# A bank of its own for the ranks, and a new order of TensorE's pieces, in a dispatch stage

**Profiler page.** How to read it: one execution, slowest core, us unless ns; L and a number is a source line. 1 busy time by engine, 2 the same in 40 slices (tenths; PEclk the granted TensorE clock), 3 DMA queues, 4 the chain that set the end, 5 groups by cost and what they waited for, 6 DMA issues and landing times.

```text
span 489.6 us, 7581 instructions
## 1 busy us (share of the span) xinstructions
PE 448.2 (92%) x2184; PEld 289.8 (59%) x2184; DVE 360.3 (74%) x849; ACT 355.7 (73%) x557; POOL 298.6 (61%) x261
## 2 busy tenths in 40 slices
PE   8997999999999988888889898869999999999982
PEld 5332444443333333345666676659999999999731
DVE  5888999999999999999988975624333433555246
ACT  3989999999999999954655566346666666566437
POOL 4763778877787778772776667704555455655430
PEclk9998999999999999999999999979999999999998
DMA  8031336673434343200111111131222222222095
GB/s 270 12 109 63 88 90 202 214 252 117 147 128 146 132 154 132 90 2 7 50 50 50 45 47 54 49 94 55 66 68 81 72 61 59 63 63 60 15 349 162
DMA packets 41192, 48.55 MB, mean 99 GB/s; under 512 B 5616, under 2 KB 25266, under 8 KB 41152
## 3 DMA queue, kind: packets, MB, share of 16 engines
q1 hardware_dynamic: 35792, 39.07, 24.5%
q0 software_dynamic: 5216, 8.70, 5.7%
q10 hardware_dynamic: 144, 0.31, 0.3%
HBM read 19.17 MB, written 29.11 MB: 99 GB/s over the span
## 4 chain that ended last, share of the span: by engine, by line
PE 42%; DVE 36%; ACT 8%; issue 7%; POOL 3%; DMA 3%; SPq 0%; DVEq 0%; ACTq 0%; POOLq 0%
PE routed_ph L1461 13%; PE routed_po L1474 13%; DVE memory_y_raw L760 10%; DVE memory_prod L751 9%; PE memory_nsum L608 4%; DVE memory_feat L736 3%; PE dispatch_sph L959 3%; ACT finish_xo L1675 2%; PE routed_px L1449 2%; POOL table_scratch L1153 2%; PE memory_ph L592 1%; POOL memory_feat L491 1%; PE memory_pk L531 1%; ACT memory_feat L379 1%; DVE memory_query L731 1%
## 5 line engine op out<-in xcount | busy, mean ns | idle before, releaser
L491 POOL TENSOR_TENSOR memory_feat<-memory_feat,memory_p_tok 128x1024 f32<-128x1024 f32 x64 | 121.6, 1924 | 35.7 <-ACT memory_feat L386 31.6
L608 PE MATMUL memory_nsum<-memory_feat,tri 128*128 128x512 f32 x256 | 116.4, 597 | 5.8 <-ACT memory_last_rows L399 3.3
L1437 POOL DMA_INDIRECT pick_scratch<-routed_ob,routed_xg x71 | 71.8, 1011 | 73.0 <-DVE routed_ob L1558 59.6
L608 PEld LDWEIGHTS memory_nsum<-memory_feat,tri 128*128 128x128 f32 x256 | 47.2, 190 | 63.9 <-issue 60.3
L1153 POOL DMA_INDIRECT table_scratch<-dispatch_xrow,dispatch_slot x64 | 62.3, 973 | 30.9 <-issue 15.3
L1558 DVE TENSOR_SCALAR routed_ob<-routed_po,routed_xg 128x128 f32<-128x128 f32 x71 | 22.6, 348 | 72.8 <-PE routed_po L1474 72.8
L1507 ACT ACTIVATE routed_rel<-routed_ph 128x512 f32<-128x512 f32 x71 | 42.3, 597 | 46.2 <-PE routed_ph L1461 46.2
L1461 PE MATMUL routed_ph<-routed_xs,routed_w1c 128*128 128x256 f32 (+1 forms) x368 | 72.5, 341 | 0.0
L1474 PE MATMUL routed_po<-routed_w2c,routed_hid 128*128 128x128 f32 x568 | 71.1, 275 | 0.5 <-ACT routed_hid L1516 0.5
L751 DVE TENSOR_TENSOR memory_prod<-memory_nsum,memory_query 128x1024 f32<-128x1024 f32 x58 | 68.4, 1217 | 1.3 <-PE memory_nsum L608 1.3
L1474 PEld LDWEIGHTS routed_po<-routed_w2c,routed_hid 128*128 128x128 f32 x568 | 67.0, 192 | 0.8 <-ACT routed_hid L1516 0.7
(11 more groups left out here) (189 smaller groups left out, 646.3 us busy)
## 6 DMA issues: line engine op xcount, KB each, us to landing
table_scratch<-memory_blank SPq DMA_DIRECT2D x68, 260.0 KB, 2.6
finish_pick<-pick_scratch SPq DMA_DIRECT2D x16, 256.0 KB, 5.4
routed_xg<-table_scratch SPq DMA_DIRECT2D x25, 130.0 KB, 2.2
w<-w_up SPq DMA_DIRECT2D x9, 256.0 KB, 2.7
w<-w_down SPq DMA_DIRECT2D x9, 256.0 KB, 3.1
x_tok<-x SPq DMA_DIRECT2D x4, 512.0 KB, 3.7
out<-finish_xo SPq DMA_DIRECT2D x7, 256.0 KB, 2.3
routed_xg<-table_scratch SPq DMA_DIRECT2D x21, 65.0 KB, 1.9
```

Of the source, the lines that this page charges most:

```text
L491: nc.gpsimd.tensor_tensor(v, v, pv, ALU.mult).then_inc(wfeat_done, 1)
L608: last = nc.tensor.matmul(nsum[:, o:o + 512], tri[:], feat[:, i % U, h, q * 512:(q + 1) * 512], start=True, stop=True)
L1437: nc.gpsimd.indirect_dma_start(out=pick_dram, in_=ob[:, u, h, :], in_offset=None, out_offset=bass.IndirectOffsetOnAxis(ap=xg[:, t % XU, h, ...
```

**Old kernel.**

| what | us |
|---|---|
| time, median of 3 (lowest, highest) | 493.22 (491.83, 495.79) |
| the profiled execution's own time | 491.47 |
| its span | 489.6 |
| PE busy | 448.2 (92%) |
| DVE busy | 360.3 (74%) |
| ACT busy | 355.7 (73%) |
| POOL busy | 298.6 (61%) |

**Reference program.**

```python
x = layernorm(x + attn(x, ...))                 # attn ends in silu(y) @ W_out
...
flat = x.reshape(T, D)                          # T = 4096, D = 128
logits = flat @ router_w.T                      # E = 8
probs = softmax(logits); topk_p, topk_i = top_k(probs, 2)
topk_w = topk_p / topk_p.sum(-1, keepdims=True)
out = sum over e of mlp(flat, w_fc[e], w_proj[e]) * combine[:, e:e + 1]
out = out + mlp(flat, shared_fc, shared_proj)   # mlp = square(relu(x @ w_fc.T)) @ w_proj.T
x = layernorm(x + out)
```

**Change tried.** The ranks of groups 1 to 7 and the total are written to a PSUM bank of their own (`prank`, in place of an unused one); group 0 keeps the bank that it shares with the logits. The semaphores that `route` and `rank` wait for follow from that. On TensorE, `down(g - 1, 0)` moves from behind `route(g + 1)` to between `turn_x(g + 1)` and `up(g, 1)`, and `turn_y(g + 3)` moves from behind `up(g, 3)` to right behind `rank(g + 1)`. ScalarE's copies `keep_y` and one `silu` move forward with them. The seventh scatter of group 0 also waits for the ranks of group 1.

```diff
--- before.py
+++ after.py
@@ -842,10 +842,10 @@
         pb = ps("pb")
         sph = [ps(f"sph{i}") for i in range(2)]
         spo = ps("spo")
-        ps("unused")
+        prank = ps("prank")
         px = ps("px")
         plr = ps("plr")
-        pl, pr = plr[:, 0:GT * E], plr[:, GT * E:2 * GT * E + E]
+        pl, p_total = plr[:, 0:GT * E], prank[:, GT * E:GT * E + E]
         shared_in = sem("shared_in")
         experts_in = sem("experts_in")
         chain = sem("chain")
@@ -883,6 +883,9 @@
         def group(g):
             return slice(g * GT, (g + 1) * GT)
 
+        def pr(g):
+            return prank[:, 0:GT * E] if g else plr[:, GT * E:2 * GT * E]
+
         def sync(sp, e):
             arrived = shared_in if e == E else experts_in
             sp.dma_start(w1[:, e], w_up[:, e]).then_inc(arrived, 16)
@@ -923,7 +926,8 @@
             def route(g):
                 pe.wait_ge(xT_kept, g + 1)
                 if g:
-                    pe.wait_ge(slot_done, g)
+                    pe.wait_ge(log_kept, g)
+                    pe.wait_ge(slot_done, 1)
                 else:
                     pe.wait_ge(mem.q_kept, NT // 2)
                 for t in range(GT):
@@ -934,20 +938,23 @@
             def rank(g):
                 pe.wait_ge(sel_done, g + 1)
                 pe.wait_ge(seen_done, g + 1)
-                pe.wait_ge(log_kept, g + 1)
+                if g:
+                    pe.wait_ge(slot_done, g)
+                else:
+                    pe.wait_ge(log_kept, 1)
                 sv = sel[:, g % 2].rearrange("p t e -> p (t e)")
-                nc.tensor.matmul(pr[:, 0:GT * E], tri_r[:], sv, start=True, stop=False)
+                nc.tensor.matmul(pr(g), tri_r[:], sv, start=True, stop=False)
                 for t in range(GT - 1):
-                    nc.tensor.matmul(pr[:, (t + 1) * E:GT * E], ones_r[:],
+                    nc.tensor.matmul(pr(g)[:, (t + 1) * E:], ones_r[:],
                                      sel[:, g % 2, t:t + 1, :].broadcast_to([P, GT - 1 - t, E]), start=False, stop=False)
-                nc.tensor.matmul(pr[:, 0:GT * E], ones_r[:],
+                nc.tensor.matmul(pr(g), ones_r[:],
                                  seen[:, g % 2].unsqueeze(1).broadcast_to([P, GT, E]), start=False, stop=True
                                  ).then_inc(rank_done, 1)
 
             def total():
                 pe.wait_ge(seen_done, NG + 1)
                 pe.wait_ge(slot_done, NG)
-                nc.tensor.matmul(pr[:, GT * E:], ones_r[:], seen[:, NG % 2], start=True, stop=True).then_inc(total_done, 1)
+                nc.tensor.matmul(p_total, ones_r[:], seen[:, NG % 2], start=True, stop=True).then_inc(total_done, 1)
 
             def up(g, q):
                 n = g * FC + q
@@ -1006,8 +1013,8 @@
                 up(1, 2)
                 down(0, 2)
                 rank(2)
+                turn_y(4)
                 up(1, 3)
-                turn_y(4)
                 down(0, 3)
                 for g in range(2, NG):
                     if g + 2 < NG:
@@ -1015,20 +1022,20 @@
                     up(g, 0)
                     if g + 1 < NG:
                         turn_x(g + 1)
+                    down(g - 1, 0)
                     up(g, 1)
                     if g + 1 < NG:
                         route(g + 1)
-                    down(g - 1, 0)
                     down(g - 1, 1)
                     if g + 1 < NG:
                         rank(g + 1)
                     else:
                         total()
+                    if g + 3 < NG:
+                        turn_y(g + 3)
                     up(g, 2)
                     down(g - 1, 2)
                     up(g, 3)
-                    if g + 3 < NG:
-                        turn_y(g + 3)
                     down(g - 1, 3)
                 for t in range(GT):
                     down(NG - 1, t)
@@ -1116,21 +1123,25 @@
                     if g == 0:
                         second_row(1)
                     if 1 < g < NG - 1:
+                        if g == 4:
+                            silu(7)
                         slope(g + 1)
                         weigh(g + 1)
+                        if g + 3 < NG:
+                            keep_y(g + 3)
                     relu(g, 2)
                     square(g, 2)
                     if g < 2:
                         slope(g + 1)
                         weigh(g + 1)
-                    elif g == 4:
-                        silu(7)
+                    if g == 1:
+                        keep_y(4)
                     relu(g, 3)
                     square(g, 3)
-                    if g == 2:
+                    if g == 0:
+                        keep_y(3)
+                    elif g == 2:
                         silu(6)
-                    if g + 3 < NG:
-                        keep_y(g + 3)
             return tail, rest
 
         def gpsimd(pool):
@@ -1150,6 +1161,8 @@
                     n = g * GT + t
                     for r in range(2):
                         pool.wait_ge(hid_done if r else up_done, g * FC + t + 1)
+                        if n == GT - 1 and r == 0:
+                            pool.wait_ge(rank_done, 2)
                         nc.gpsimd.indirect_dma_start(
                             out=table, in_=xrow[:, r, n, :], in_offset=None,
                             out_offset=bass.IndirectOffsetOnAxis(ap=slot[:, r, n:n + 1], axis=0)
@@ -1248,7 +1261,7 @@
 
             def place(g):
                 dve.wait_ge(rank_done, g + 1)
-                link(nc.vector.tensor_tensor(base[:], pr[:, 0:GT * E].rearrange("p (t e) -> p t e", e=E),
+                link(nc.vector.tensor_tensor(base[:], pr(g).rearrange("p (t e) -> p t e", e=E),
                                              off[:].unsqueeze(1).broadcast_to([P, GT, E]), ALU.add))
                 link(nc.vector.tensor_tensor(hit[:], base[:].unsqueeze(1).broadcast_to([P, 2, GT, E]), hot[:, g % 2],
                                              ALU.mult))
@@ -1262,7 +1275,7 @@
 
             def table_of_tiles():
                 dve.wait_ge(total_done, 1)
-                n_e = pr[:, GT * E:]
+                n_e = p_total
                 link(nc.vector.tensor_tensor(fills[:], n_e.unsqueeze(2).broadcast_to([P, E, MOST]),
                                              steps[:, 0].unsqueeze(1).broadcast_to([P, E, MOST]), ALU.is_ge))
                 link(nc.vector.tensor_reduce(whole[:, 0], fills[:], AX.X, ALU.add))
```

**Predicted.** It took the loop from one group's router logits to the next, through VectorE and TensorE, as the bound; +1.8 for groups 3 and 7 and +0.1 each for 4 and 6 gave +2.0, partly hidden: 494.8 us, range 490.5 to 498.5.

**After the run.** The kernel now needs 0.85% more time.

The changed kernel takes 498.33 us, median of 21 (494.50 to 500.01); the kernel before takes 492.75 us in the same comparison, median of 21 (490.77 to 495.79). The ratio is 1.0085, with a 95% interval of 1.0061 to 1.0109: slower by 0.85%, which is 4.2 us. The means (493.04 and 497.22) differ by as much, the medians by 5.6. The profiled execution took 499.00 us (span 497.2), so it is one of the longer ones, and its span stands 7.6 us over the 489.6 of before. The times of the changed kernel lie in two heaps, nine from 494.5 to 496.1 and twelve from 497.2 to 500.0.

A forecast was written before the change was run, and what follows sets the result against it.

The forecast's parts named there:

- The part that the forecast thought might be hidden: Of the +2.0 us sum over the whole change, half a microsecond may be hidden.
- the price where the turn waits for VectorE: Groups 3 and 7: down piece between turn and router product makes the product 0.9 us later, +1.8 us together.
- groups 4 and 5 cost nothing: Group 4: earlier turns and copies save 0.8 to 1.0 us, net +0.1; group 5: VectorE's reduction runs meanwhile, 0.
- +0.1 us for group 6: Before group 6: earlier turns and copies take 0.8 to 1.0 us off the output projection's wait, about paying the down piece.
- the bank and the hold count 0: Bank removes waits that bind nowhere, 0; hold delays group 0's seventh scatter under 0.5 us on idling GpSimd, 0.
- The rival: TensorE's order sets most groups: copies' 2.2 us and part of 5.5 us go, 490 us; no chance of its own given.

The follow-up runs named there:

- the kernel with both fillings: Changed kernel with 14 identity turns ahead of rank(5) and 8 more ahead of up(0,0), against the kernel before: 495.13 us, ratio 1.0039 (1.0012 to 1.0066).

**Why the prediction was nearly right, and where it missed.**

The forecast was 494.8 us, 2.0 us of sum with a part of it hidden, in a range of 490.5 to 498.5 and mostly within 1%. The measured change is +4.2 us by the ratio of 1.0085, which is within 1%. The median of 498.33 us lies 0.17 us under the upper end, and that it does is luck: twelve of the 21 executions took 497.2 to 500.0 us. The main mechanism was right, a piece of work moved into a hand-over between two engines; the size was half of what it should be, as one group was priced too low and TensorE's clock was left out. The part that the forecast thought might be hidden did not show.

**The main cause.** The first down piece of the shared expert was moved between TensorE's turn of a group's normalised rows and its router product. It makes VectorE wait longer for the router logits (9.9 us in all against 5.5), and TensorE then waits for the selection that VectorE makes of them (5.5 against 1.3). With this piece alone put back, and the bank, the earlier turns and the hold left in, the kernel took 491.54 us, 0.9974 of before (0.9942 to 1.0006). With it moved alone it took 500.02 us, 1.0156 of before.

**Right: the price where the turn waits for VectorE.** The forecast gave 0.9 us each in groups 3 and 7. From the start of the turn of group 3 to VectorE's copy of its logits it went from 2.42 to 3.41 us (+0.99), and from the logits of group 6 to those of group 7 from 10.83 to 11.91 (+1.08).

**Right: groups 4 and 5 cost nothing.** The forecast said that before group 4 the earlier turns and copies, which spare the output projection a wait, pay for the down piece, to +0.1 us. From the logits of group 3 to those of group 4 it took 11.96 us before and 11.94 after. Both terms were larger than the forecast's 0.8 to 1.0 and 0.9: the turn of group 4 came 1.27 us earlier behind the logits of group 3, and its own logits 1.25 us later behind the turn. In group 5 VectorE has a reduction to do, which covers the piece: +0.03.

**Wrong: +0.1 us for group 6, and no term for the clock.** The sum said that in group 6, as in group 4, the earlier turns and copies take 0.8 to 1.0 us away and so pay for the down piece. It took that from the total of four waits, 2.2 us, and the longest, 1.0. One by one the output projections of the kernel before waited 0.49, 1.01, 0.49 and 0.16 us; the 1.01 stands ahead of the turn of group 4, the 0.16 ahead of that of group 6 (timeline: start, us, what, in brackets the idle time before):

```profile
259.94 1.16 PE L909 MATMUL dispatch_pb<-w_out,dispatch_syT 128*128 128x128 f32 x8 [1.01 <-ACT dispatch_syT L1050]
...
284.07 1.16 PE L909 MATMUL dispatch_pb<-w_out,dispatch_syT 128*128 128x128 f32 x8 [0.16 <-ACT dispatch_syT L1050]
```

From the choice of group 5 to the logits of group 6 the changed kernel took 1.65 us more. The larger part is TensorE's granted clock: it fell to 0.58 and 0.57 for 4 us (282 to 286 us), where it stays at 1.00 before. With 14 useless turns of TensorE in its idle time ahead of the ranks of group 5 the clock stayed at 1.00, and the step took 0.5 us more than before instead of 1.65: the turn of group 6 came 0.74 us earlier behind those ranks, where it met a wait for VectorE's rows, and the logits 1.25 us later behind the turn. Over the whole loop, from the turn of group 3 to the last eight scatters, that kernel took 59.60 us, the changed one 60.73, and the one before 57.01. So of the +3.72 us 2.59 are order, near the forecast of 2.0, and 1.13 are clock, which the forecast did not have at all. The split rests on profiles, and a second pair bears it out: the step from choice to logits took 12.85 us in two profiles with the fall and 11.72 and 11.70 in the two with filled idle time.

That the moved piece and the falling clock belong together is borne out by the profiles, but not proved. Each of the three kernels profiled without the moved piece (the one before, the bank alone, the piece put back) keeps 1.00 inside the loop; of the five with it four fall there once or more, and the one that does not has its idle time filled. TensorE's total wait ahead of the ranks is 1.3 us before, 2.2 with the piece put back and 5.5 after: one piece fewer stands between the router product and the ranks. A single idle stretch does not decide it, though: the kernel with the piece put back idles 1.92 us ahead of the ranks of group 5 and keeps its clock. The Trainium skill, "TensorE: Matmul & The Clock Gate", section "What's actually happening", says that the low level is the default and that activity releases it; the fall at 283 us behind an idle stretch agrees, and the 1.92 us without a fall show that it is no matter of one gap alone.

**Right: the bank and the hold count 0.** With the ranks' own bank alone the kernel took 491.76 us (0.9977, 0.9946 to 1.0008). Without the hold, which lets the seventh scatter of group 0 wait for the ranks of group 1, the changed kernel took 497.06 us (1.0076), and its loop was 60.73 us, the same as with it. The forecast had the held scatter wait under half a microsecond, which was too little: its engine stood idle for 2.2 us in the changed kernel's profile and for 1.5 in that with the 14 turns, which has no low clock there, instead of 0.30. The time was there to spare, as the 1.35 us of idle time ahead of the next group's scatters went down to 0.31.

**The rival.** The forecast's other side said that TensorE's own order sets most groups, so that the 2.2 us of waits for ScalarE's copies and part of VectorE's 5.5 us of waits for logits go and the kernel is no longer slower. The 2.2 us did go, but VectorE's wait rose to 9.9 us. Without the moved down piece the rest of the change does shorten the loop, from 57.01 to 55.67 us, by less than the whole kernel's interval can show.

**What stays open.** The profile of the changed kernel is 7.6 us longer than that of before, not 4.2. Another low clock, at 228 us, cost some 1.8 us ahead of the loop, and the routed start and finish cost 0.85 and 1.30 us more. At 228 us the two programs have done the same work in the same times up to then, with the same 1.1 us of idle time, so nothing in the two profiles ties it to the change. The same low phase stands in the profile with the down piece put back, which is not slower. Whether the changed kernel meets it more often was not settled, but the executions hint at it. In the comparison of 21 each, the kernel before has 16 at 490.8 to 493.7 us and five at 494.7 to 495.8, the changed one nine at 494.5 to 496.1 and twelve at 497.2 to 500.0. The lower parts differ by 2.7 us in the mean, the upper parts by 3.7. With five of 21 in its upper part the changed kernel would be 2.9 us slower, an estimate from these means, and the other 1.3 of the 4.2 us would come from how often the upper part is met.

**What to carry to other kernels.**

Where two engines hand one small result back and forth, count the time from the producer's last write to the consumer's first read, and let only work that the copy in between hides stand in it: here one up piece of 0.86 us stood beside ScalarE's copy, and a second piece of 0.9 us was paid in full in every group where the turn waited. When a change is to take waits away, read each of them at the group where it counts, and not their sum: of 2.2 us in four waits, 1.01 stood where it could pay for the piece and 0.16 at the other such place. Fill pieces belong behind the product that the other engine waits for, where its own work hides them. And when a piece is taken out of a waiting time, price the idle stretch that it leaves too, since TensorE's clock fell in the loop in four of the five profiles with the moved piece and in none of the three without it.

**What the runs showed of the hardware.**

TensorE's granted clock differed between two executions at a place where the work and its times had been equal up to then: ahead of the first up piece the profiles of the kernel before and of the changed one both idle 1.1 us from 226.6 us, and then one has 1.00 and the other 0.50. Two matmuls of 128x512 took 1.10 us at the one and 2.04 at the other. The Trainium skill, "TensorE: Matmul & The Clock Gate", section "What's actually happening", says that the number of a kernel's first matmuls that run at the low clock differs from run to run. These two traces are of two programs and show a fall, not a start, but a like difference between executions.

The idle stretches just ahead of such a fall are under 2 us here (1.1 at 226.6 us, 1.73 ahead of the ranks of group 5, 0.94 ahead of those of group 6 in the kernel with both fillings), and stretches as long passed without a fall in other profiles (1.1, 1.92 and 0.94 us). The two falls of the changed kernel's profile cost about 1.8 and 1.1 us.
